# A four-step graph network on one core: VectorE's order in a tick, slot gates read in one instruction, and where the MLP's groups are placed

## The diff under test

VectorE's list for a tick is put in another order, in which the scan, operations that read PSUM and operations on two operands in SBUF follow each other in turns; the dense tile's last three operations move one tick later, and the dense pre-activation moves from the end of the tick into the middle of the next. Buffers for the dense tiles grow from two to three (three to four for the turned x). ScalarE's dense tanh moves from the start to the end of its tick. The slot gates of a half (two PSUM banks) are read by one instruction instead of two, by the sigmoid and by the two VectorE operations. TensorE's bias matmuls for a slot half move to the end of the tick before their gates. In the first stage more MLP groups are done between the sort's turns (41 of 50 passes before the count instead of 24), with later stores of x rows, and in the second the edge rows are taken up every 45/16 of a tick instead of every 51/16.

```diff
-ROW_AT = 38
-ROW_STEP = 51
+ROW_AT = 37
+ROW_STEP = 45
+XI_BEFORE = 35
...
-        hTb = [carve(BW) for b in range(2)]
-        xTb = [carve(BW) for b in range(3)]
-        Rb = [carve(BW) for b in range(2)]
-        Zb = [carve(BW) for b in range(2)]
+        hTb = [carve(BW) for b in range(3)]
+        xTb = [carve(BW) for b in range(4)]
+        Rb = [carve(BW) for b in range(3)]
+        Zb = [carve(BW) for b in range(3)]
         Db = [carve(BW) for b in range(3)]
...
-        bank = [ctx.enter_context(nc.psum_tensor(f"bank{b}", [P, 4 * P], F32)) for b in range(8)]
+        psum = ctx.enter_context(nc.psum_tensor("psum", [P, 8 * 4 * P], F32))
+        bank = [psum[:, b * 4 * P:(b + 1) * 4 * P] for b in range(8)]
+        slot_gates = [psum[:, (1 + 2 * b) * 4 * P:(3 + 2 * b) * 4 * P].rearrange("p (u f) -> p u f", u=4) for b in range(2)]
...
-                    work = len(ls) * (2 if m >= 15 else 1)
-                    res.append((kk[k], 0 if m >= 15 else min(work // 4, 1)))
+                    res.append((kk[k], 0 if m >= 15 else (len(ls) + 1) // 4 if len(ls) > 3 else 0))
                     k ^= 1
                     if m >= 15:
-                        res.append((pp[p], work // 5))
+                        res.append((pp[p], (len(ls) + 1) // 2))
                         p ^= 1
                     lay = L
...
-        MLP_FIRST = 3
+        MLP_FIRST = 5
...
-                while xi_at < (i - 10 if i < MLP_SORT else MLP_SORT - 10 + (i - MLP_SORT) // 2):
+                while xi_at < i // 2 - 1:
                     store_xi(xi_at)
                     xi_at += 1
...
+            while xi_at < XI_BEFORE:
+                store_xi(xi_at)
+                xi_at += 1
...
-                if n >= 2 and xi_at < GROUPS:
+                if n % 5 in (0, 2) and xi_at < GROUPS:
                     store_xi(xi_at)
                     xi_at += 1
...
-            def gates_s(k):
-                first = 1 + k % 2 * 2
+            def bias_s(k):
                 if k >= 2:
                     pe.wait_ge(S["rz_ready"], k - 1)
                     pe.wait_ge(S["s_pre"], k - 1)
                 for h in range(2):
-                    nc.tensor.matmul(bank[first + h][:, :], ones_bf[:, :], bias_rows[:, :], start=True, stop=False, skip_group_check=True)
+                    nc.tensor.matmul(bank[1 + k % 2 * 2 + h], ones_bf[:, :], bias_rows[:, :], start=True, stop=False, skip_group_check=True)
+
+            def gates_s(k):
                 pe.wait_ge(S["scanned"], k + 1)
                 pe.wait_ge(S["h_copied"], k + 1)
                 for u in range(4):
-                    mm = nc.tensor.matmul(bank[first + u // 2][:, u % 2 * 4 * HID:(u % 2 + 1) * 4 * HID], X[k % 2][:, u * P:(u + 1) * P],
+                    mm = nc.tensor.matmul(slot_gates[k % 2][:, u, :], X[k % 2][:, u * P:(u + 1) * P],
                                           gate_w[:, :], start=False, stop=(u == 3), skip_group_check=True)
                 mm.then_inc(S["sg_ready"], 1)
...
-                if 2 <= tick < HALVES + 2:
-                    back_b(tick - 2)
+                if 3 <= tick < HALVES + 3:
+                    back_b(tick - 3)
                 if tick + 1 < HALVES:
                     turn_b(tick + 1)
+                if k is not None:
+                    bias_s(k)
...
-                for h in range(2):
-                    rz = v3(RZs[k % 2], 4)[:, 2 * h:2 * h + 2, :]
-                    ins = nc.scalar.activation(rz, v3(bank[1 + k % 2 * 2 + h][:, :], 2)[:, :, 0:2 * HID], ACT.Sigmoid)
-                ins.then_inc(S["rz_ready"], 1)
+                nc.scalar.activation(v3(RZs[k % 2], 4), slot_gates[k % 2][:, :, 0:2 * HID], ACT.Sigmoid).then_inc(S["rz_ready"], 1)
...
             def tanh_b(m):
                 act.wait_ge(S["b_pre"], m + 1)
-                nc.scalar.activation(Rb[m % 2], Rb[m % 2], ACT.Tanh, bias=bi_col[:, 2:3]).then_inc(S["b_n"], 1)
+                nc.scalar.activation(Rb[m % 3], Rb[m % 3], ACT.Tanh, bias=bi_col[:, 2:3]).then_inc(S["b_n"], 1)
...
-                nc.scalar.activation(Rb[m % 2], bank[5][:, 0:BW], ACT.Sigmoid, bias=b_rz[:, 0:1]).then_inc(S["b_r"], 1)
+                if m >= 3:
+                    act.wait_ge(S["b_h"], m - 2)
+                nc.scalar.activation(Rb[m % 3], bank[5][:, 0:BW], ACT.Sigmoid, bias=b_rz[:, 0:1]).then_inc(S["b_r"], 1)
                 if m >= B_TILES:
                     copy_x_b(m)
-                if m >= 2:
-                    act.wait_ge(S["b_gated"], m - 1)
-                nc.scalar.activation(Zb[m % 2], bank[5][:, BW:2 * BW], ACT.Sigmoid, bias=b_rz[:, 1:2]).then_inc(S["b_z"], 1)
+                if m >= 3:
...
             for tick in range(len(TICK) + 2):
                 k, last, last2 = slot_at(tick), slot_at(tick - 1), slot_at(tick - 2)
-                if 1 <= tick <= HALVES:
-                    tanh_b(tick - 1)
                 if last2 is not None:
                     tanh_s(last2)
                 if k is not None:
                     copy_h(k)
-                if 3 <= tick < HALVES + 3:
-                    copy_back_b(tick - 3)
+                if 4 <= tick < HALVES + 4:
+                    copy_back_b(tick - 4)
                 if tick < HALVES:
                     copy_turn_b(tick)
                 if last is not None:
                     sigmoid_s(last)
                 if tick < HALVES:
                     sigmoids_b(tick)
+                if 1 <= tick <= HALVES:
+                    tanh_b(tick - 1)
...
             def s_rhn(k):
                 dve.wait_ge(S["rz_ready"], k + 1)
-                for h in range(2):
-                    c = cand_of(k)[:, 2 * h:2 * h + 2, :]
-                    ins = TT(c, v3(bank[1 + k % 2 * 2 + h][:, :], 2)[:, :, 2 * HID:3 * HID], c, ALU.mult)
-                ins.then_inc(S["s_rhn"], 1)
+                c = cand_of(k)
+                TT(c, slot_gates[k % 2][:, :, 2 * HID:3 * HID], c, ALU.mult).then_inc(S["s_rhn"], 1)
 
             def s_pre(k):
                 dve.wait_ge(S["s_rhn"], k + 1)
-                for h in range(2):
-                    c = cand_of(k)[:, 2 * h:2 * h + 2, :]
-                    ins = TT(c, c, v3(bank[1 + k % 2 * 2 + h][:, :], 2)[:, :, 3 * HID:4 * HID], ALU.add)
-                ins.then_inc(S["s_pre"], 1)
+                c = cand_of(k)
...
             for tick in range(len(TICK) + 2):
                 k, last, last2 = slot_at(tick), slot_at(tick - 1), slot_at(tick - 2)
-                if 1 <= tick <= HALVES:
-                    diff_b(tick - 1)
+                if 2 <= tick < HALVES + 2:
+                    diff_b(tick - 2)
+                if last2 is not None:
+                    s_diff(last2)
                 if k is not None:
                     scan(k)
-                if last2 is not None:
-                    s_diff(last2)
-                if 1 <= tick <= HALVES:
-                    gate_b(tick - 1)
+                if 2 <= tick < HALVES + 2:
+                    gate_b(tick - 2)
                 if last2 is not None:
                     s_gate(last2)
                 if 1 <= tick <= HALVES:
-                    add_b(tick - 1)
+                    pre_b(tick - 1)
+                if 2 <= tick < HALVES + 2:
+                    add_b(tick - 2)
                 if last2 is not None:
                     s_add(last2)
                 if last is not None:
                     s_rhn(last)
-                if B_TILES <= tick < HALVES + 12:
+                if B_TILES <= tick < HALVES + 13:
                     norm_b(tick - B_TILES)
                 if last is not None:
                     s_pre(last)
-                if tick < HALVES:
-                    pre_b(tick)
                 ahead = slot_at(tick + 1)
                 if ahead is not None and ahead % 2 == 0:
                     make_msg(ahead // 2)
```

More of the change, by code:

```diff
@@ L506, in _ @@
                     load_dense(tick + 3)
[L507 to L510, removed]
+                if 4 <= tick < B_TILES + 4:
+                    store_dense(tick - 4)
+                if tick >= B_TILES + 13 and (tick - 13) % 4 == 0:
+                    for m in range(tick - 13, tick - 9):
                         if m < HALVES:
@@ L763, in gates_b @@
                 for g in range(2):
-                    mm = nc.tensor.matmul(bank[5][:, g * BW:(g + 1) * BW], gate_pair[:, g * P:(g + 1) * P], hTb[m % 2], start=True, stop=True)
+                    mm = nc.tensor.matmul(bank[5][:, g * BW:(g + 1) * BW], gate_pair[:, g * P:(g + 1) * P], hTb[m % 3], start=True, stop=True)
                 mm.then_inc(S["b_grz"], 1)
@@ L770, in gates_b @@
                         nc.tensor.transpose(bank[6][:, (2 + a) * P:(3 + a) * P], x_in[m % 4][:, a * P:(a + 1) * P], ident[:, :])
-                nc.tensor.matmul(bank[6][:, 0:BW], gate_pair[:, 2 * P:3 * P], hTb[m % 2], start=True, stop=True).then_inc(S["b_gn"], 1)
+                nc.tensor.matmul(bank[6][:, 0:BW], gate_pair[:, 2 * P:3 * P], hTb[m % 3], start=True, stop=True).then_inc(S["b_gn"], 1)
```

(58 more changed lines are left out.)

## What the kernel has to compute

```python
# x: 100000 x 64, 50000 edges sorted by dst; edge_index = (src, dst)
msg_base = relu(edge_attr @ W1.T + b1) @ W2.T + b2
h = x
for _ in range(4):
    msg = msg_base * h[dst]
    agg = segment_sum(msg, src, num_segments=100000)
    h = gru_cell(agg, h, W_ih, b_ih, W_hh, b_hh)   # r, z sigmoid; n tanh(i_n + r * h_n)
return layernorm(x + h)
```

## The kernel as it stood

| what | value |
|---|---|
| time, median of 3 | 4339.68 us |
| the profiled execution's own time | 4339.06 us |
| its span in the trace | 4337.3 us |
| VectorE busy | 3378.2 us (78%) |
| TensorE busy | 3073.0 us (71%) |
| GpSimd busy | 2973.1 us (69%) |
| ScalarE busy | 2210.6 us (51%) |
| first scan to last scan (third stage) | 1279.2 to 3787.6 us |
| counting matmuls | 257.5 to 489.9 us |

### Profiler output for the unedited kernel

How to read it: one execution, slowest core, us unless ns; L and a number is a source line. 1 busy time by engine, 2 the same in 40 slices (tenths; PEclk the granted TensorE clock), 3 DMA queues, 4 the chain that set the end, 5 groups by cost and what they waited for, 6 DMA issues and landing times. The chain is left out here.

```text
span 4337.3 us, 58430 instructions
## 1 busy us (share of the span) xinstructions
PE 3073.0 (71%) x14599; PEld 2181.6 (50%) x14759; DVE 3378.2 (78%) x9218; ACT 2210.6 (51%) x5245; POOL 2973.1 (69%) x2757
## 2 busy tenths in 40 slices
PE   4579799999978878788888888888878887600000
PEld 2333344444446666666666667776767776500000
DVE  7888777777768888878878889999989998799600
ACT  1111278888866555656656666666666665311000
POOL 7777525666648777767777577766476776477777
PEclk9589899999989999999999999999999999855555
DMA  3766596777756565645555455556554444222100
GB/s 68 92 79 89 88 201 199 202 211 205 201 146 143 133 136 127 138 122 135 133 132 132 126 142 145 140 139 143 128 128 119 120 118 109 67 62 62 43 20 19
DMA packets 693015, 535.98 MB, mean 124 GB/s; under 512 B 432080, under 2 KB 563419, under 8 KB 692685
## 3 DMA queue, kind: packets, MB, share of 16 engines
q1 hardware_dynamic: 604877, 431.59, 39.6%
q0 software_dynamic: 87808, 100.64, 12.8%
HBM read 315.80 MB, written 218.81 MB: 123 GB/s over the span
## 5 line engine op out<-in xcount | busy, mean ns | idle before, releaser
L546 POOL DMA_INDIRECT early<-table,src_row x1176 | 1342.5, 1142 | 579.8 <-issue 363.1
L747 PE MATMUL bank<-gate_w,early 128*128 128x256 f32 x3136 | 785.6, 396 | 0.0
L747 PEld LDWEIGHTS bank<-gate_w,early 128*128 128x128 f32 x3136 | 628.4, 200 | 133.9 <-issue 8.0
L546 POOL DMA_INDIRECT early<-edge_rows,edge_idx x392 | 371.2, 947 | 332.5 <-issue 210.0
L1290 DVE TENSOR_TENSOR_SCAN early<-early,bank 64x512 f32<-64x512 f32 x392 | 497.2, 1268 | 110.7 <-PE bank L734 79.2
L546 POOL DMA_INDIRECT early<-xm,src_node x392 | 467.5, 1192 | 155.1 <-issue 119.2
L699 PE MATMUL bank<-dense,gate_pair 128*128 128x512 f32 x1176 | 544.6, 600 | 7.1 <-DVE dense L1242 5.4
L734 PE MATMUL bank<-ident,early 128*128 128x128 f32 x1568 | 254.6, 288 | 379.7 <-issue 342.9
L605 POOL DMA_INDIRECT out_dram<-msgb,rep_idx x392 | 399.6, 1019 | 170.8 <-issue 126.8
L764 PE MATMUL bank<-dense,gate_pair 128*128 128x256 f32 x1568 | 430.3, 398 | 90.5 <-ACT dense L910 88.5
L546 POOL DMA_INDIRECT msgb<-x_dram,early x392 | 387.7, 989 | 119.3 <-issue 119.3
(11 more groups left out here) (183 smaller groups left out, 6764.7 us busy)
## 6 DMA issues: line engine op xcount, KB each, us to landing
early<-run_mask SPq DMA_DIRECT2D x196, 256.0 KB
dense<-table SPq DMA_DIRECT2D x390, 128.0 KB
table<-dense SPq DMA_DIRECT2D x194, 256.0 KB, 2.3
table<-early SPq DMA_DIRECT2D x147, 256.0 KB, 2.1
early<-table SPq DMA_DIRECT2D x147, 256.0 KB, 4.3
xm<-dense SPq DMA_DIRECT2D x98, 260.0 KB, 4.1
table<-dense SPq DMA_DIRECT2D x195, 128.0 KB
dense<-x_dram SPq DMA_DIRECT2D x195, 128.0 KB
```

Of the source, the lines that this page charges most:

```text
L546: pool.indirect_dma_start(out=o, out_offset=None, in_=rows, in_offset=bass.IndirectOffsetOnAxis(ap=idx, axis=0)).then_inc(s, 16)
L747: mm = nc.tensor.matmul(bank[first + u // 2][:, u % 2 * 4 * HID:(u % 2 + 1) * 4 * HID], X[k % 2][:, u * P:(u + 1) * P], gate_w[:, :], star ...
```

## Expected

The third stage was taken as bound by GpSimd's gathers, then by VectorE. Gains of 85 (waits), 65 (gathers) and 20 (count), less 5 (sort), made 165; less 10 for new waits, 155 us: 4185 us, 4115 to 4260 in 8 of 10.

## On the chip

New time over old: 0.9529, so faster.

The changed kernel takes 4135.23 us (median of 4 runs, 4130.07 to 4138.04), the kernel before 4338.96 us beside it: a ratio of 0.9529, with a 95% interval of 0.9513 to 0.9546. That is 204 us less. The profiled execution has a span of 4131.2 us.

The account below looks back on a forecast made before the run.

Parts of the forecast that it names:

- GpSimd binds the first half of the third stage, VectorE the second: Third stage: gathers fill GpSimd first, 12.0 us per two ticks; later VectorE paces at about 6.5 us a tick, GpSimd sparing 100.
- The gathers' excess over the undisturbed 0.94 us, 0.26 us, falls by a third, worth 65 us: Third stage, first half: VectorE runs of two to three instead of five shorten some 750 gathers by 0.09 us each.
- Removed waits for the tanh and the transposes are worth 85 us, only where VectorE binds: Third stage: nearly all 190 us of VectorE's waits go, paying in about half the stage: 95 us, 85 counted.
- Reading the gates in one instruction counts as nothing: Third stage: one-instruction reads of the gates were given no gain in the sum.
- 17 MLP passes out of the count save 20 us; the sort pays 5: Count stage stalls 28.9 us at 25 MLP passes; 17 fewer save 20, costing perhaps 5 in a sort with TensorE mostly idle.
- The faster row pace changes nothing: Second stage: no gain from faster edge rows, since the dense chain between VectorE and ScalarE binds it.
- 10 us off for new waits: Deduction of 10 us from the 165 us sum, for new waits between the tighter engines.
- The way to the other side: Third stage: shorter runs disturb more gathers, mean 1.20 to 1.35 us, GpSimd binds throughout, near 4450 us; slower given 0.06.

## Review

### Why the prediction was right in direction and range, and where its terms missed

The forecast was 155 us less; measured were 204, inside the range. The main cause of the gain is the new order of VectorE's tick, together with the lag of the dense work by one tick: with both undone the changed kernel took 4273.7 instead of 4135.2 us, 138 of the 204. The larger part is the order's. Before, five operations on two SBUF operands stood in a row, and a gather that GpSimd prepared beside them took up to 2.20 us instead of 0.94. With that row alone put back into the changed kernel, it took 4230.4 us: 95 us more, all of it in message steps 1 and 2, where GpSimd binds.

- *GpSimd binds the first half of the third stage, VectorE the second.* Right. Putting the long row back moved steps 1 and 2 alone; undoing the dense work's lag on top of it moved steps 3 and 4 up (39 and 19 us) and steps 1 and 2 down. But GpSimd had less to spare in the second half than the 100 us in 500 that were read from the windows before: the window from 2650 to 3150 us holds a boundary between steps, with no gather starting for 51 us, and the 274 gathers in its first 450 us leave GpSimd about 52 us. With gathers of 1.21 us and 0.30 us between them, as with the long row put back, four take 6.0 us, the whole of a tick there.
- *The gathers' excess over the undisturbed 0.94 us, 0.26 us, falls by a third, worth 65 us.* The mechanism was right and the term too small. In step 1 the mean fell from 1.192 to 1.054 us, an excess over 0.94 us of 0.25 falling to 0.11; over steps 1 and 2 together it fell from 1.185 to 1.070, an excess of 0.245 falling to 0.13. That is about half, and 0.115 us on 784 gathers are 90 us, as much as the two steps gained (91). A third had no more behind it than the number of operations in a row. The timeline before shows the size. A gather that began at 1406.84 us met the last four of the row of five (L1350 dense gate, L1319 slot gate, L1354 dense add, L1331 slot add) and lasted to 1409.03, 0.90 us after the row's end at the start of L1302:

```profile
1406.79 0.41 DVE L1350 TENSOR_TENSOR dense<-dense 128x256 f32<-128x256 f32 x1
1406.84 2.19 POOL L546 DMA_INDIRECT early<-xm,src_node  x1 [0.30 <-issue]
1407.13 0.41 DVE L1319 TENSOR_TENSOR early<-early 128x256 f32<-128x256 f32 x1
...
1407.46 0.41 DVE L1354 TENSOR_TENSOR dense<-dense 128x256 f32<-128x256 f32 x1
...
1407.80 0.41 DVE L1331 TENSOR_TENSOR early<-early 128x256 f32<-128x256 f32 x1
...
1408.13 0.47 DVE L1302 TENSOR_TENSOR early<-bank,early 128x128 f32<-128x128 f32 x2
```

  After the change the row there is two long (L1355 dense add, L1332 slot add; L1306 reads PSUM), and a gather that begins with it takes 1.24 us:

```profile
1410.36 1.24 POOL L551 DMA_INDIRECT early<-xm,src_node  x1 [0.31 <-issue]
1410.37 0.41 DVE L1355 TENSOR_TENSOR dense<-dense 128x256 f32<-128x256 f32 x1
...
1410.70 0.41 DVE L1332 TENSOR_TENSOR early<-early 128x256 f32<-128x256 f32 x1
...
1411.04 0.41 DVE L1306 TENSOR_TENSOR early<-psum,early 128x256 f32<-128x256 f32 x1
```

  In a row of five a gather loses what is left of the row when it arrives: in steps 1 and 2 before, 76 gathers began with 1.2 to 1.4 us of the row ahead of them and lost 1.22 to 1.27 us each. In a pair it loses less than that: the one shown had 0.67 us of the pair ahead and lost 0.30. The longer the row, the more gathers fall into it and the longer each one waits, so breaking a row of five into pairs saves more than a third. Why a pair costs less than its own length was not found. The Trainium skill (SBUF — State Buffer, "Who interferes with whom") says that a VectorE instruction with two SBUF inputs contends with a GpSimd instruction that reads SBUF. The traces agree with it, if the preparation of a gather whose indices lie in SBUF counts as such an instruction: 2.19 us beside the rest of a row of five, 1.24 us beside a pair, 0.94 us undisturbed.
- *Removed waits for the tanh and the transposes are worth 85 us, only where VectorE binds.* The place was right, the size too large. From the first tile with a layer norm to the last scan these two waits fell from 99 to 27 us, and undoing the lag cost 58 us in steps 3 and 4 and 43 in all (4273.7 against 4230.4 us, both with the long row). That part of the stage still got 98 us shorter (1366.5 to 1268.1 us), since two terms were left out. Reading the gates in one instruction is worth 24 us there, and moving the bias matmuls out of the chain between transpose and gates is worth 25 us in all (21 in the third stage), of which 8 lie in the last 24 ticks, which carry no dense work. The lag was only ever undone with its third buffers left in place, so what these do alone is not known.
- *Reading the gates in one instruction counts as nothing.* Right as a sum (4135.2 us, and 4131.4 with two instructions again), but not for that reason: 24 us gained where VectorE binds, 20 us lost where GpSimd does.
- *17 MLP passes out of the count save 20 us; the sort pays 5.* The count ended 19.4 us earlier (470.5 against 489.9), and the sort paid 1.6, though TensorE was busy for 125 of its 257 us before and so not mostly idle. *The faster row pace changes nothing*, the second stage staying as it was, is the step that failed: the stage took 754 instead of 745 us, as TensorE waited early in it for a load of x, which it hadn't before (TensorE's wait in the trace after, 499 to 1253 us):

```profile
PE psum L690 <- DMA dense<-x_dram: 10.2, 1, 10.2
```

  The size of this wait is not steady. In the traces of five kernels with the new plan it is 2.5 to 13.4 us, the second stage takes 742 to 755 us, and the third begins at 1256.0 to 1271.8 us; in three with the old plan there is no such wait, the stage takes 743.5 to 745.3 us, and the third begins at 1275.4 to 1279.2 us. Nothing shows that the row pace itself costs time. That this load was held up by the stores of x rows that the new plan puts off until then was not tested. The net, with the old plan put back, is 9 us (4144.1 against 4135.2 us), and 4 to 23 us by the starts of the third stage.
- *10 us off for new waits* were not needed for the third stage: in VectorE's list no new wait shows beyond those for the gathers, which take the place of old ones. The new wait stood in the second stage, where none was forecast.
- *The way to the other side, more and shorter rows disturbing more gathers and the mean rising to 1.35 us*: its first half happened, its second did not. In steps 1 and 2, 470 of the 784 gathers took over 0.99 us, where 301 had before; but 14 took over 1.41 us, where 177 had, and the mean fell. (By its own terms this way ends near 4469 us and not 4450.)

The parts don't add up exactly. Taken out of the changed kernel, the order is worth 95 us, the lag 43 (with the long row), the bias matmuls 25, the first stages 9, and the reads nothing: 172 of 204. By the third stage alone, which leaves out the scatter ahead of it, they are worth 108, 42, 21, 5 and 4: 180 of its 194. With the row and the lag both undone, 64 us are left; in the profiled executions 68, of which 23 lie ahead of the third stage and 34 in steps 3 and 4, where the one-instruction reads were worth 24 us and the bias matmuls 9. This rest was not split up by a run.

The order alone, put into the kernel before, gave nothing: it took 4350.3 against 4339.2 us, slower. Its gathers were short, but the operation that broke the row waited 102 us for its sigmoid in steps 3 and 4. In the changed kernel the dense pre-activation, which the lag moves into mid-tick and which reads PSUM, breaks the row instead, and the wait for that sigmoid is 27 us from 1250 to 3650 us. So this order paid only with the lag; another one that would do without it was not tried.

### What to carry to other kernels

Where GpSimd prepares indirect DMAs and VectorE works beside it, look at the spread of the gathers' times and not only at their mean: a floor of 0.94 us with a tail to 2.2 us points to rows of VectorE operations on two SBUF operands, and putting PSUM operations or a scan between them shortened the tail at no cost of work. Choose for that an operation whose input has long been ready, if need be by moving a whole chain one tick later; an operation that must wait gives it all back. And name the binding engine of each stage before pricing a removed wait: the same lag, with the long row in place, was worth 58 us where VectorE bound, and cost 26 where GpSimd did. Last, before you credit a few microseconds to an edit, look at when the stage begins: here kernels with the same first two stages began the third up to 16 us apart.

### What the runs showed of the hardware that was not expected

The loss beside a row is not proportional to it: a gather that met a row of five lost all that was left of the row (1.22 to 1.27 us with 1.2 to 1.4 us left), one that met a pair 0.30 us of 0.67.

Halving the number of VectorE's PSUM reads of the gates didn't help everywhere. Start to start, in steps 3 and 4, the product over a slot half takes 0.33 us as one 128x256 instruction and 0.40 us as two of 128x128, and the steps where VectorE binds got 24 us shorter; but in steps 1 and 2 the gathers beside them took 1.070 instead of 1.046 us, and those steps, where GpSimd binds, got 20 us longer. One reading is that a PSUM operation is the time in which GpSimd is let through, so that shortening it lengthens what it shields; no run tested this, and ScalarE's sigmoid was joined and split with the two VectorE operations.
